# Cross-attention for eight batches: searches of 512 keys, two a step, with two search banks and three side banks

## The diff under test

A search takes 512 keys instead of 400. The 1601 keys are 3 pieces of 512 and a tail of 65, so a quad has 24 searches of 512 columns and 2 tail searches, each of four 66-column matmuls (two pairs of heads x two text halves) reduced by one instruction. That is 26 in 13 steps, two in every step. Search banks go from 3 to 2 and side banks from 2 to 3. Before the first batch, the last six V units go among the first searches, and the second batch's statistics move behind the last K unit. When the last search of the last batch is done, the search banks serve as two more score banks, and the mixes of those steps are made for two steps at a time.

```diff
+FIND = 512
+BIG = S // FIND
+TAIL = S - BIG * FIND
+BIG_FINDS = QUAD * TC * BIG
-FINDS = QUAD * TC * PIECES
+FINDS = BIG_FINDS + 2
...
+FIRST_V = 7
 def first_step(unit):
+    if unit[1] == "V":
+        return 21 if unit[2] < FIRST_V else 35 + 2 * (unit[2] - FIRST_V)
...
-SCORE_BANKS, FOUND_BANKS, SIDE_BANKS = 2, 3, 2
+SCORE_BANKS, FOUND_BANKS, SIDE_BANKS = 2, 2, 3
+FREE_STEP = LAST_SEARCH + 1
+def score_place(b, at):
+    if b < B - 1 or at < 2 * FREE_STEP:
+        return at % SCORE_BANKS
+    return (at - 2 * FREE_STEP) % (SCORE_BANKS + FOUND_BANKS)
...
 # find, on TensorE
-                nc.tensor.matmul(found[:, at % FOUND_BANKS, 0:hi - lo],
-                                 q_rows[first:first + ALL_ROWS, b % 2, pair, P * c:P * (c + 1)],
-                                 k_rows[first:first + ALL_ROWS, pair, lo:hi], start=True, stop=True)
+                if piece < BIG:
+                    mm = nc.tensor.matmul(bank[:, 0:FIND], q_rows[rows, b % 2, pair, P * c:P * (c + 1)],
+                                          k_rows[rows, pair, FIND * piece:FIND * (piece + 1)], ...)
+                else:
+                    for i in range(2 * TC):
+                        pair = 2 * q + i // TC
+                        mm = nc.tensor.matmul(bank[:, TAIL_EVEN * i:TAIL_EVEN * (i + 1)],
+                                              q_rows[rows, b % 2, pair, P * (i % TC):P * (i % TC + 1)],
+                                              k_rows[rows, pair, FIND * BIG:FIND * BIG + TAIL_EVEN], ...)
...
 # search, on VectorE
+                    last = nc.vector.tensor_reduce(
+                        piece_max[:, q % 2, first:first + 2 * TC, piece],
+                        bank[:, 0:2 * TC * TAIL_EVEN].rearrange("p (i s) -> p i s", s=TAIL_EVEN)[:, :, 0:TAIL],
+                        AX.X, ALU.max)
...
-                        if unit[0:3] == ("K", PIECES - 1, 0):
+                        if unit[0:3] == ("K", 2 * PIECES - 1, 0):
                             second_statistics()
```

More of the change, by code:

```diff
@@ L64 @@
 CUTS = [min(2 * -(-S_EVEN * p // (2 * PIECES)), S) for p in range(PIECES + 1)]
-FINDS = QUAD * TC * PIECES
+FIND = 512
+BIG = S // FIND
+TAIL = S - BIG * FIND
+TAIL_EVEN = TAIL + TAIL % 2
+BIG_FINDS = QUAD * TC * BIG
+FINDS = BIG_FINDS + 2
 LINKS = 4
@@ L101 @@
          for step, names in sorted(SIDES.items()) for name in names.split()]
-FIRST_STEP = {"QT": 0, "QP": 0, "K": 20, "V": 20}
+FIRST_STEP = {"QT": 0, "QP": 0, "K": 20}
+FIRST_V = 7
 def first_step(unit):
+    if unit[1] == "V":
+        return 21 if unit[2] < FIRST_V else 35 + 2 * (unit[2] - FIRST_V)
     return min(FIRST_STEP.get(unit[1], STEPS), unit[0])
@@ L128 @@
 MIXED_COPY = {2 * -(-SC * (q + 1) // 2) % STEPS: q for q in range(QUADS)}
+FREE_STEP = LAST_SEARCH + 1
+LAST_QUAD = SC * (QUADS - 1)
 LAST_MIXES = {}
 for k in range(STEPS):
-    LAST_MIXES.setdefault((k + (2 if k > 0 and k % SC == 0 else 1)) % STEPS, []).append(k)
+    if k < FREE_STEP or k == LAST_QUAD - 1:
+        at = k + (2 if k > 0 and k % SC == 0 else 1)
+    elif k < LAST_QUAD:
+        at = min(k + 2 + (LAST_QUAD - k) % 2, LAST_QUAD)
+    else:
+        at = min(k + 2 + (k - LAST_QUAD + 1) % 2, STEPS)
+    LAST_MIXES.setdefault(at % STEPS, []).append(k)
 LAST_MIXED_COPY = {SC * (q + 1) % STEPS: q for q in range(QUADS)}
@@ L149, in mixed_copy, with last_score @@
     return (b, q) if q is not None and 0 <= b < B else None
-SCORE_BANKS, FOUND_BANKS, SIDE_BANKS = 2, 3, 2
+SCORE_BANKS, FOUND_BANKS, SIDE_BANKS = 2, 2, 3
 HALVES = 2 * STEPS
+def score_place(b, at):
+    if b < B - 1 or at < 2 * FREE_STEP:
+        return at % SCORE_BANKS
+    return (at - 2 * FREE_STEP) % (SCORE_BANKS + FOUND_BANKS)
+def last_score(b, at):
+    for back in range(1, HALVES):
+        n = at - back
+        if score_place(b if n >= 0 else b - 1, n % HALVES) == score_place(b, at):
+            return n
+    return None
 PE_ORDER = "fAfBf"
@@ L243, in xattn_kernel @@
         rstd = sb("rstd", [P, SC])
-        piece_max = sb("piece_max", [P, 2, QUAD * TC, PIECES])
+        piece_max = sb("piece_max", [P, 2, QUAD * TC, BIG + 1])
         neg_max = sb("neg_max", [P, QUAD * TC])
@@ L348, in find_of @@
         def find_of(n):
-            par, piece, c, pair = 1 - n % 2, n // 2 % PIECES, n // (2 * PIECES) % TC, n // (2 * PIECES * TC)
+            if n >= BIG_FINDS:
+                return 1 - n % 2, 0, BIG
+            par, piece, c, pair = 1 - n % 2, n // 2 % BIG, n // (2 * BIG) % TC, n // (2 * BIG * TC)
             return 2 * pair + par, c, piece
@@ L356, in row_tiles, with score_bank @@
             return (1 - found_first[0], found_first[0])
+        def score_bank(b, at):
+            place = score_place(b, at)
+            return scores[:, place, :] if place < SCORE_BANKS else found[:, place - SCORE_BANKS, :]
         def parts_of_k(n, half):
@@ L385, in weight_bank @@
         def weight_bank(n):
-            return (found[:, 1, :], found[:, 2, :], scores[:, 0, :], scores[:, 1, :])[n]
+            return (found[:, 1, :], mixed[:, :], scores[:, 0, :], scores[:, 1, :])[n]
         def normalise(engine, c):
@@ L533, in later_setup @@
             def later_setup():
+                pe.wait_ge(dve_ready, 1)
                 for n in (0, 1, 3):
@@ L541, in later_setup @@
                 mm.then_inc(full["MT"], 1)
-                pe.wait_ge(dve_ready, 1)
             def free_first(at):
@@ L633, in score @@
                 at = 2 * k + half
-                last = [n for n in range(at - HALVES, at) if n % HALVES % SCORE_BANKS == at % SCORE_BANKS][-1]
-                wait(pe, probs_ready, HALVES * b + last + 1)
+                last = last_score(b, at)
+                if last is None:
+                    pe.wait_ge(found_taken, FINDS * QUADS * B)
+                else:
+                    wait(pe, probs_ready, HALVES * b + last + 1)
                 if b == 0 and at < SCORE_BANKS:
@@ L643, in score @@
                 for j in range(2):
-                    mm = nc.tensor.matmul(scores[:, at % SCORE_BANKS, T * j:T * (j + 1)],
+                    mm = nc.tensor.matmul(score_bank(b, at)[:, T * j:T * (j + 1)],
                                           k_rows[first:first + ALL_ROWS, 2 * q + j, P * c:P * (c + 1)],
@@ L662, in find @@
                 j, c, piece = find_of(n)
-                first, pair = TILE * (j % 2), 2 * q + j // 2
-                lo, hi = CUTS[piece], CUTS[piece + 1] + CUTS[piece + 1] % 2
-                nc.tensor.matmul(found[:, at % FOUND_BANKS, 0:hi - lo],
-                                 q_rows[first:first + ALL_ROWS, b % 2, pair, P * c:P * (c + 1)],
-                                 k_rows[first:first + ALL_ROWS, pair, lo:hi], start=True, stop=True)\
-                    .then_inc(found_full, 1)
+                first = TILE * (j % 2)
+                rows = slice(first, first + ALL_ROWS)
+                bank = found[:, at % FOUND_BANKS, :]
+                if piece < BIG:
+                    pair = 2 * q + j // 2
+                    mm = nc.tensor.matmul(bank[:, 0:FIND], q_rows[rows, b % 2, pair, P * c:P * (c + 1)],
+                                          k_rows[rows, pair, FIND * piece:FIND * (piece + 1)], start=True, stop=True)
+                else:
+                    for i in range(2 * TC):
+                        pair = 2 * q + i // TC
+                        mm = nc.tensor.matmul(bank[:, TAIL_EVEN * i:TAIL_EVEN * (i + 1)],
+                                              q_rows[rows, b % 2, pair, P * (i % TC):P * (i % TC + 1)],
+                                              k_rows[rows, pair, FIND * BIG:FIND * BIG + TAIL_EVEN],
+                                              start=True, stop=True)
+                mm.then_inc(found_full, 1)
             def mix(b, k):
@@ L809, in body @@
                             nc.scalar.activation(probs[:, k % PROBS, 2 * T * half:2 * T * (half + 1)],
-                                                 scores[:, at % SCORE_BANKS, :], ACT.Exp)\
+                                                 score_bank(b, at), ACT.Exp)\
                                 .then_inc(probs_ready, 1)
@@ L837, in search @@
                 j, c, piece = find_of(n)
-                width = CUTS[piece + 1] - CUTS[piece]
                 dve.wait_ge(found_full, FINDS * quad + n + 1)
-                nc.vector.tensor_reduce(piece_max[:, q % 2, TC * (2 * (j % 2) + j // 2) + c, piece:piece + 1], found[:, at % FOUND_BANKS, 0:width],
-                                        AX.X, ALU.max).then_inc(found_taken, 1)
+                bank = found[:, at % FOUND_BANKS, :]
+                if piece < BIG:
+                    row = TC * (2 * (j % 2) + j // 2) + c
+                    last = nc.vector.tensor_reduce(piece_max[:, q % 2, row, piece:piece + 1], bank[:, 0:FIND],
+                                                   AX.X, ALU.max)
+                else:
+                    first = 2 * TC * (j % 2)
+                    last = nc.vector.tensor_reduce(
```

(15 more changed lines are left out.)

## What the kernel has to compute

```python
a = layer_norm(audio_kv) * gamma + beta
Q = (x @ Wq.T)   # heads (16, 256, 16)
K = (a @ Wk.T)   # heads (16, 1601, 16)
V = (a @ Wv.T)
scores = einsum('bhtd,bhsd->bhts', Q, K) * 16 ** -0.5   # then the mask
attn = softmax(scores, axis=-1)
out = einsum('bhts,bhsd->bhtd', attn, V) @ Wo.T
result = x + tanh(gate) * out
```

## Baseline

| what | value |
| --- | --- |
| profiled execution, its own time | 831.78 us |
| its span | 830.0 us |
| TensorE matmul busy | 805.0 us (97%) |
| VectorE busy | 635.3 us (77%) |
| ScalarE busy | 588.8 us (71%) |
| 200 to 300 us: TensorE, VectorE, ScalarE busy | 99.68, 80.63, 75.44 us |
| 60 to 80 us, first searches: granted clock | 0.51 |
| search reductions, 400 elements | 1024 x 564 ns |
| exponentials, 128x512 | 832 x 596 ns |
| starts of V's matmuls of 256 columns, one after the other | 0.12 us apart |
| starts of K's matmuls of 400 columns, one after the other | 0.18 us apart |

### One profiled run, no edit

How to read it: one execution, slowest core, us unless ns; L and a number is a source line. 1 busy time by engine, 2 the same in 40 slices (tenths; PEclk the granted TensorE clock), 3 DMA queues, 4 the chain that set the end, 5 groups by cost and what they waited for, 6 DMA issues and landing times.

```text
span 830.0 us, 19953 instructions
## 1 busy us (share of the span) xinstructions
PE 805.0 (97%) x7517; PEld 536.7 (65%) x7517; DVE 635.3 (77%) x1571; ACT 588.8 (71%) x1109; POOL 343.8 (41%) x344
## 2 busy tenths in 40 slices
PE   5989999999999999999999999999999999999997
PEld 4955666666666666666666666666666666665553
DVE  5697788777977788777887788777887777788820
ACT  4713867787677867787677877788677877777674
POOL 6483422964058431874139530775129640110000
PEclk9875999999999999999999999999999999999999
DMA  4856475086633677075741768055650837244000
GB/s 146 191 86 87 104 132 97 3 122 157 106 46 51 102 146 135 2 103 151 105 75 27 112 145 142 9 79 137 113 106 2 124 66 118 34 65 61 28 2 13
DMA packets 49887, 73.30 MB, mean 88 GB/s; under 512 B 13160, under 2 KB 43384, under 8 KB 49792
## 3 DMA queue, kind: packets, MB, share of 16 engines
q1 hardware_dynamic: 49104, 72.03, 48.4%
q10 hardware_dynamic: 688, 0.00, 0.0%
HBM read 25.78 MB, written 6.87 MB: 39 GB/s over the span
## 4 chain that ended last, share of the span: by engine, by line
PE 84%; DVE 8%; DMA 3%; SPq 3%; issue 1%; ACT 0%; DVEq 0%; ACTq 0%
PE found L665 24%; PE mixed L683 23%; PE sides L381 17%; PE scores L644 11%; DVE piece_max L840 5%; PE sides L590 3%; SPq L460 2%; PE sides L609 2%; PE sides L626 2%; DMA audio<-in_ctx 1%; PE sides L614 1%; DMA text<-in_x 1%; DVE bn L920 1%; DVE audio L391 1%; PE sides L602 1%
## 5 line engine op out<-in xcount | busy, mean ns | idle before, releaser
L840 DVE TENSOR_REDUCE piece_max<-found 128x1 f32<-128x400 f32 (+2 forms) x1024 | 539.5, 564 | 124.3 <-PE found L665 119.9
L809 ACT ACTIVATE probs<-scores 128x512 f32<-128x512 f32 x832 | 452.0, 596 | 169.6 <-PE scores L644 167.1
L665 PE MATMUL found<-k_rows,q_rows 51*128 51x400 f32 (+1 forms) x1024 | 339.8, 400 | 5.9 <-DVE piece_max L840 4.3
L644 PE MATMUL scores<-q_rows,k_rows 51*128 51x256 f32 x1664 | 303.3, 311 | 1.1 <-ACT probs L809 0.7
L665 PEld LDWEIGHTS found<-k_rows,q_rows 51*128 51x128 f32 x1024 | 192.3, 189 | 147.7 <-DVE piece_max L840 97.9
L683 PE MATMUL mixed<-probs,v_rows 128*17 128x256 f32 x3328 | 226.6, 385 | 0.2 <-ACT probs L809 0.2
L644 PEld LDWEIGHTS scores<-q_rows,k_rows 51*128 51x128 f32 x1664 | 208.4, 186 | 13.0 <-ACT probs L809 9.7
L683 PEld LDWEIGHTS mixed<-probs,v_rows 128*17 128x17 f32 x3328 | 74.3, 97 | 75.5 <-issue 20.4
L391 POOL TENSOR_SCALAR audio<-audio,mean_var,rstd 128x256 f32<-128x256 f32 x91 | 110.1, 1221 | 22.7 <-DVE rstd L945 20.2
L1056 POOL TENSOR_TENSOR rstd<-var_eps,minus_half 128x13 f32<-128x13 f32 x8 | 19.6, 2456 | 156.3 <-DVE var_eps L929 156.3
L1092 POOL CAST audio_hi<-audio_t 128x512 fp32r<-128x512 f32 (+1 forms) x49 | 27.7, 566 | 92.9 <-ACT audio_t L759 92.9
(11 more groups left out here) (106 smaller groups left out, 659.1 us busy)
## 6 DMA issues: line engine op xcount, KB each, us to landing
k_rows<-k_parts SPq DMA_DIRECT2D x360, 100.1 KB
audio<-in_ctx SPq DMA_DIRECT2D x24, 512.0 KB, 6.4
q_rows<-q_scratch SPq DMA_DIRECT2D x48, 128.0 KB, 4.5
q_scratch<-q_parts SPq DMA_DIRECT2D x8, 512.0 KB, 7.1
k_rows<-v_rows SPq DMA_DIRECT2D x24, 100.1 KB
text<-in_x SPq DMA_DIRECT2D x8, 256.0 KB, 2.8
residual<-in_x SPq DMA_DIRECT2D x8, 256.0 KB, 4.2
out_dram<-result SPq DMA_DIRECT2D x8, 256.0 KB, 2.3
```

Source lines behind the costliest of these rows:

```text
L644: mm = nc.tensor.matmul(scores[:, at % SCORE_BANKS, T * j:T * (j + 1)], k_rows[first:first + ALL_ROWS, 2 * q + j, P * c:P * (c + 1)], q_ro ...
L665: nc.tensor.matmul(found[:, at % FOUND_BANKS, 0:hi - lo], q_rows[first:first + ALL_ROWS, b % 2, pair, P * c:P * (c + 1)], k_rows[first:fir ...
L809: nc.scalar.activation(probs[:, k % PROBS, 2 * T * half:2 * T * (half + 1)], scores[:, at % SCORE_BANKS, :], ACT.Exp)\
L840: nc.vector.tensor_reduce(piece_max[:, q % 2, TC * (2 * (j % 2) + j // 2) + c, piece:piece + 1], found[:, at % FOUND_BANKS, 0:width], AX.X ...
```

## A guess before measuring

TensorE was taken to bound the kernel where the change acts. From 834 us, 24 came off in steady state, 8 were added for stalls, 5 came off at the end and 4 at the start: about 809 us, range 792 to 828.

## On the chip

The kernel now needs 2.4% more time.

After the change the kernel takes 856.05 us, the median of 4 runs (850.0 to 857.09), beside 833.44 us for the kernel before. The ratio is 1.0245, with a 95% interval of 1.0183 to 1.0308. The prediction was 809 us, faster. Some executions of a kernel fall into a slower state, and the ratios leave them out: of the seven runs of the kernel before in the experiments two, of 846.86 and 848.16 us, don't count.

A forecast was written before the change was run, and what follows sets the result against it.

The forecast's parts named there:

- a mere 8 us allowed for new stalls: Steady state: with two search banks, a step's first search waits for the previous step's first reduction, mostly hidden; 8 us allowed.
- the strongest way to the other side: Two banks tie TensorE to VectorE: 0.15 us stall in 416 steps adds 62 us, about 863; slower by over 1%: 0.08.
- The third search: Steps with three searches: dropping the third saves 0.25 us on average in 192 steps, 48 us.
- The tails: Tail searches in the steady state: cost put at no more than 3 us.
- 24 had been forecast before stalls: Steady state: 48 us from third searches, less 21 for longer searches and at most 3 for tails, about 24 us saved.
- The start: Before the first batch: six V units moved into the first searches, which VectorE paces, give 4 us.
- searches grown by 112 columns: Each step's searches: 112 more columns cost about 0.05 us once per step, 21 us over 416 steps.
- VectorE gets no more work in all: VectorE: 768 reductions of 512 and 64 tails replace 1024 of 564 ns, no more work in all.
- the end gains from more score banks: Last 18 steps: two more score banks take 0.5 us off each pair of steps, 4 to 5 us.

## Review

### Why the prediction was wrong

- **The main cause: the third search bank was given away.** With the whole change but three search banks and two side banks the kernel took 826.2 us, a ratio of 0.988 to the kernel before; with the change as made the ratio is 1.025. A batch takes 95.4 us before, 97.35 with the change, and 93.4 with the third search bank put back. So the longer searches do give 2 us a batch, and the lost bank takes 3.9. The side bank that went the other way doesn't count: mixes and side units take 56.3 or 56.4 us a batch in each of these kernels. A batch has 52 steps, and a step holds two searches and the scores of one chunk of keys. With two banks a step's second search needs the bank of the second search of the step before. In a step that was read, that search had started at 424.71 us, and VectorE was through with it only at 426.52, 1.81 us later, as it had done the first reduction and a piece of statistics before; the next second search started at 426.57, and the second half of the scores, which stands behind it in TensorE's order, at 426.58: 0.99 us for the step. With three banks VectorE was just as late (1.80 us), but the step took 0.66. Among the 48 steps of a batch without tail searches the second search waited for VectorE in 14 with two banks and in 1 with three, and 17 took over 0.72 us with two banks, 6 with three. The Trainium skill, "PSUM — Partial Sum Buffer", section "Summary: rules for kernel authors", says that a matmul that runs while PSUM is read should go to another bank than the one read, or at least to another quadrant, guarded by a semaphore. This kernel waits so, and the trace shows it: the matmul into the bank begins 0.05 us after its reader ends.

- **The step that failed: a mere 8 us allowed for new stalls.** That two banks tie TensorE to VectorE had been named, also as the strongest way to the other side (a stall of 0.15 us in each step), but the forecast had a step's first search waiting for the first reduction of the step before, mostly hidden behind matmuls. The wait that cost time is that of the second search for the second reduction, and the scores behind it wait too. Searches and scores take 41.0 us a batch with two banks and 37.1 with three, 3.9 x 8 = 31 us, or 0.075 us a step on average. That VectorE is busy for only 80 of 100 us says nothing on it. What counts is when a bank comes free: in the step that was read the second search would have started 1.99 us after the step before began (1.65 + 0.34), and the reduction that frees its bank ended after 2.15.

- **The third search was taken for too much.** 0.25 us each was taken, 48 us in all, from one step in front of a side unit (0.93 against 0.62 us). Steps with three searches take 0.80 us at the median, 0.18 more than steps with two, and by the means it is 0.20: 36 to 39 us.

- **The tails were taken for too little.** A step with both tail searches (for the last 65 of the 1601 keys) takes 0.88 us at best against 0.66, 32 x 0.22 = 7 us, and about 1.0 at the mean; 3 us had been allowed. By the means with three search banks the third searches give 39 us, the longer searches take 15 and the tails 8: 16 us in eight batches, where 24 had been forecast before stalls.

- **The start went the other way.** Six V units (each projects V for one chunk of keys) moved into the first searches were to give 4 us, because VectorE paces these. The first scores came 10.5 us later instead. With all V units put back ahead of the searches they start at 74.6 us in place of 81.9, and the span falls by 7.5 us. In the timeline TensorE does two searches, which fill both banks, then the V unit, and VectorE is through with both searches and stands idle (1.53 us before 55.20, 1.61 before 59.67). Besides, the granted clock was 0.50 there: V's matmuls start 0.21 us apart, six of them with their start-up take 1.58 us (52.79 to 54.37), and 0.72 had been counted. The lost bank takes its part here too. From the first search to the first scores it is 23.4 us before, 36.6 with the change, 28.6 with the V units put back ahead, and 23.25 with the third bank put back as well: 8.0 us for the V units and 5.3 for the bank. From these 13.2 us over the kernel before come off 2.7, as the first search began earlier (45.4 us, and 48.0 before). Why it began at 45.4, 46.0, 48.0 and 51.2 us in four of the kernels isn't settled.

- **What was right.** That searches grown by 112 columns cost a step about 0.05 us (0.62 to 0.66 at the median; 0.035 by the means); that VectorE gets no more work in all (635.3 and 636.6 us busy); and that the end gains from more score banks with mixes made for two steps at a time: 6.7 us in the last 18 steps, somewhat more than the 4 to 5 forecast. With the bank and the V units put back the kernel takes 817.2 us, a ratio of 0.980: a gain of 2.0%, where 3.0% had been forecast for the change.

### What to carry to other kernels

Before a buffer is taken from a ring between two engines, lay out the wait that it brings in microseconds: the consumer's end of the buffer's last use against the producer's next use, step by step, with the shortest steps. Busy shares of either engine don't show it; here a consumer that was busy for 80% held its producer up in 14 of 48 steps once the ring had two places. Filler work put between a producer's pieces pays only if the ring holds enough for the consumer to last through it; two searches didn't last through one V unit.

### What the runs showed of the hardware that had not been expected

- TensorE's granted clock stayed low for much longer. In windows of 4 us the changed kernel has 0.53 from 44 to 48 us, 0.50 from there to 88 and 0.93 from 88 to 92; the kernel before has 0.54 from 52 to 56, 0.50 to 76 and 0.55 from 76 to 80. In the changed kernel TensorE had stood idle from 40.0 to 45.4 us, until the first search. That isn't needed for the fall: with the V units ahead of the searches TensorE worked up to the first search at 46.0 us, and the clock went to 0.66 from 48 to 52 us and 0.50 behind it, among the searches. At 0.50 (1.2 GHz) V's matmuls start 0.21 us apart, at 1.00 (2.4 GHz) 0.12. The Trainium skill, "TensorE: Matmul & The Clock Gate", section "What's actually happening", says that the low clock is the default and that activity lifts it; the trace agrees, as the clock came back to 1.00 only when scores, transposes and mixes had joined the searches.
- Eight matmuls of 66 columns (528 columns) make a step longer by 0.22 us than two of 512 (1024 columns). So the columns alone don't set the length of a step; whether the weight loads do, 0.18 us for each matmul, wasn't tested.
- With three search banks the last batch, which has fewer side units, runs into a longer wait and then loses the clock. TensorE stands still 2.05 us for the maxima of a quad, which come by DMA (0.85 with the change as made, 0.48 before), and the granted clock goes to 0.50 behind it (TensorE's timeline and the windows of the kernel with three search banks and two side banks):

```profile
754.52 0.51 PE L686 MATMUL scores<-q_rows,k_rows 51*128 51x256 f32 x4 [2.05 <-DMA q_rows<-neg_scratch]
```

```profile
750.00:755.00 5.00, 2.95 (x30) 1.44 (x29) 2.97 (x5) 2.01 (x4) 0.00 (x0) 1.00 0.21 31
755.00:760.00 5.00, 4.97 (x38) 2.47 (x36) 3.55 (x6) 3.26 (x6) 0.00 (x0) 0.68 0.01 3
760.00:765.00 5.00, 5.00 (x36) 2.52 (x32) 2.58 (x4) 2.17 (x4) 0.00 (x0) 0.50 0.00 0
765.00:770.00 5.00, 5.00 (x50) 2.83 (x51) 4.03 (x9) 3.12 (x6) 0.00 (x0) 0.79 0.02 3
```

  (busy us and instructions of TensorE, its weight loads, VectorE, ScalarE and GpSimd, then the granted clock). Its last batch takes 75.1 us from the first to the last exponential, with two search banks 73.75, although each of its batches before is 3.9 us shorter.
- A reduction of 512 elements takes 684 ns and one of 400 takes 564, so 112 elements cost 120 ns; by a straight line through the two, an estimate, some 135 ns are there whatever the size (564 - 400 x 1.07).
